# Banded attention with group norm: scores and weighted sums laid over eight array places, with a new order of the work of a pair

### What is the reference?

```python
g = group_norm(x)                      # 32 groups, over all rows and tokens of an image
q, k, v = split(g @ w_in.T + b_in)     # 4 heads of 64 channels
s = einsum('bhid,bhjd->bhij', q, k) / sqrt(64)
s = where(abs(i - j) <= 16, s, -inf)   # a band of 16 to either side, within a row
o = einsum('bhij,bhjd->bhid', softmax(s), v)
out = x + o @ w_out.T + b_out          # all in float32
```

### What does the change do?

The two rows of a pair are laid out each with its own margin. Scores are made one head at a time: 64 rows and 32 columns of the array, with the two rows of the pair in opposite row halves, so that eight products in a row have eight places; q_apart with its zeros is gone, and each copy of q and k is made in pieces, the second row's halves of the lanes swapped. Sums of the second row take the other column half, and the halves that come out swapped are met by a copy of w_out with its halves swapped. ps_o and ps_y become one tensor of four banks that both use in turn. The sums of the last two pairs keep four places. TensorE's order becomes v, scores, output product, q, sums, k. VectorE adds y between the two subtractions of the peaks, and makes the low part of o after the divisions. GpSimd's subtraction for the low part of x waits, from the fourth pair on, for the division. The number of small filler products at the start of the statistics goes from 15 to 65.

```diff
-WARM_END, EVEN_UP, WARM_BEFORE = 3, 15, 12
+WARM_END, EVEN_UP, WARM_BEFORE = 3, 65, 12
...
-        xT = sb("xT", [P, 2, 2, KH, HALO + RING + LINE], F32R)
-        q_apart = sb("q_apart", [P, KH, NB, 2, QB])
-        k_sb = sb("k_sb", [P, KH, RING])
+        xT = sb("xT", [P, 2, 2, KH, TOGETHER, HALO + SEQ], F32R)
+        q_sb = sb("q_sb", [P, KH, RING])
+        k_sb = sb("k_sb", [P, KH, HALO + RING + HALO])
...
-        ps_o = psum("ps_o", [P, KH, RING])
-        ps_y = psum("ps_y", [P, TOGETHER, RING])
+        ps_oy = psum("ps_oy", [P, KH + TOGETHER, RING])
+        ps_o, ps_y = ps_oy[:, 0:KH], ps_oy[:, KH:KH + TOGETHER]
...
+        def head_lanes(s, e):
+            return slice(D * (e ^ s), D * ((e ^ s) + 1))
...
             def scores(t):
-                for n in range(NB):
-                    for m in range(KH):
-                        o = ring[2 * QB * m:2 * QB * (m + 1), KS.start + n // HB]
-                        first = KB * (n % HB)
-                        last = mm(o[:, first:first + KB], q_apart[:, m, n].rearrange("p e i -> p (e i)"),
-                                  window(k_sb[:, m], QB * n, KB))
+                for i in range(HB):
+                    for s in range(TOGETHER):
+                        first = QB * (HB * s + i)
+                        for h in range(HEADS):
+                            m, lanes = h // 2, head_lanes(s, h % 2)
+                            last = mm(ring[QB * h:QB * (h + 1), KS.start + s, KB * i:KB * (i + 1)],
+                                      q_sb[lanes, m, first:first + QB], k_sb[lanes, m, first:first + KB])
...
+            ROW_KEYS = (*range(0, HB, 2), *range(1, HB, 2))
+            def weigh(o, t, s, m, h, c, opens=True, closes=True):
+                lanes = slice(QB * h, QB * (h + 1))
+                probs = probT[lanes, t % 2, HB * KB * s:HB * KB * (s + 1)]
+                return mm(window(o[D * c:D * (c + 1)], (QB * (m - 1)) % SEQ, 2 * QB),
+                          v_sb[lanes, t % 2, HB * s + m], window(probs, (KB * m - QB) % (HB * KB), KB),
+                          start=opens and m == ROW_KEYS[0], stop=closes and m == ROW_KEYS[-1])
+            def weigh_rows(t):
+                pe.wait_ge(p_turned, TOGETHER * (t + 1))
+                if t >= 1:
+                    pe.wait_ge(y_kept, TOGETHER * t)
+                for m in ROW_KEYS:
+                    for s in range(TOGETHER):
+                        for h in range(HEADS):
+                            last = weigh(ps_oy[:, KH * s + h // 2, 0:SEQ], t, s, m, h, (h + s) % 2)
+                last.then_inc(o_done, 1)
...
             for t in range(LAST):
                 project_v(t)
+                scores(t)
                 if t >= 2:
                     project_out(t - 2)
-                scores(t)
+                project_q(t + 1)
                 if t >= 1:
-                    weigh_pair(t - 1)
-                project_q(t + 1)
+                    weigh_rows(t - 1)
                 project_k(t + 1)
...
             def keep_k(t, m):
-                act.activation(k_sb[:, m], ring[:, KS.start + m], ACT.Identity,
-                               bias=b_in[:, KH + m:KH + m + 1]).then_inc(k_kept, 1)
+                bias = b_in[:, KH + m:KH + m + 1]
+                act.activation(k_sb[:, m, HALO:HALO + SEQ], ring[:, KS.start + m, 0:SEQ], ACT.Identity, bias=bias)
+                for e in range(2):
+                    lanes = slice(D * e, D * (e + 1))
+                    last = act.activation(k_sb[head_lanes(1, e), m, HALO + SEQ:HALO + RING],
+                                          ring[lanes, KS.start + m, SEQ:RING], ACT.Identity, bias=bias[lanes])
+                last.then_inc(k_kept, 1)
...
             def keep_q(t, m):
-                for e in range(2 if t >= 1 else 1):
-                    lanes = slice(D * e, D * (e + 1))
-                    last = act.activation(q_apart[lanes, m, :, e],
-                                          ring[lanes, QV.start + m].rearrange("p (a b) -> p a b", b=QB),
+                if t >= 1:
+                    act.activation(q_sb[:, m, 0:SEQ], ring[:, QV.start + m, 0:SEQ],
+                                   ACT.Identity, bias=bq[:, m:m + 1], scale=QSCALE)
+                for s, e in ((1, 0), (1, 1)) if t >= 1 else ((0, 0), (1, 0)):
+                    lanes, row = slice(D * e, D * (e + 1)), slice(SEQ * s, SEQ * (s + 1))
+                    last = act.activation(q_sb[head_lanes(s, e), m, row], ring[lanes, QV.start + m, row],
                                           ACT.Identity, bias=bq[lanes, m:m + 1], scale=QSCALE)
...
                 pool.wait_ge(xhi_made, t + 1)
-                pool.tensor_tensor(xT[:, h, 1, :, tokens], x_centred[:], xT[:, h, 0, :, tokens].bitcast(F32),
-                                   ALU.subtract).then_inc(xlo_made, 1)
+                if t >= 3:
+                    pool.wait_ge(p_made, TOGETHER * (t - 1))
+                pool.tensor_tensor(low[:, :, TOKENS], x_centred[:].rearrange("p k (s c) -> p (k s) c", s=TOGETHER),
+                                   high[:, :, TOKENS].bitcast(F32), ALU.subtract).then_inc(xlo_made, 1)
...
                 turn_v(t)
-                if t >= 2:
-                    keep_y(t - 2)
                 if t == 0:
                     lower_by_rows(t)
                 else:
                     mask_scores(t)
                     find_peaks(t)
+                    lower_scores(t, 0)
+                    if t >= 2:
+                        keep_y(t - 2)
+                    lower_scores(t, 1)
+                for s in range(TOGETHER):
+                    divide_exps(t, s)
                 if t >= 1:
                     o_low(t - 1)
-                for s in range(TOGETHER):
-                    divide_exps(t, s)
```

More of the change, by code:

```diff
@@ L68, in banded_attention @@
     HALO = BAND
-    LINE = 16
+    TOKENS, KEYS = slice(HALO, HALO + SEQ), slice(0, SEQ)
     GS = C // GROUPS
@@ L199, in banded_attention @@
         x_centred = sb("x_centred", [P, KH, RING])
+        wo_hi_other = sb("wo_hi_other", [P, KH, C], F32R)
+        wo_lo_other = sb("wo_lo_other", [P, KH, C], F32R)
         ring = psum("ring", [P, 2 * KH, RING])
-        ps_o = psum("ps_o", [P, KH, RING])
-        ps_y = psum("ps_y", [P, TOGETHER, RING])
+        ps_oy = psum("ps_oy", [P, KH + TOGETHER, RING])
+        ps_o, ps_y = ps_oy[:, 0:KH], ps_oy[:, KH:KH + TOGETHER]
         ps_bias = ps_y[:, 0, 0:C]
@@ L248, in banded_attention @@
         wo_split = sem("wo_split")
+        wo_other_in = sem("wo_other_in")
         bq_made = sem("bq_made")
@@ L267, in banded_attention @@
         v_turned = sem("v_turned")
-        apart_cleared = sem("apart_cleared")
+        margins_cleared = sem("margins_cleared")
         s_done = sem("s_done")
@@ L310, in last_weighed, with o_by_rows @@
             return (ring[:, QV], ps_o)[s][:, :, 0:SEQ]
+        def o_by_rows(t):
+            if t == LAST - 1:
+                return ps_o, heads_out(t)[:, 0], heads_out(t)[:, 1]
+            hi, lo = (oT[:, part].rearrange("p k (s q) -> p s k q", s=TOGETHER) for part in range(2))
+            return ps_oy[:, :, 0:SEQ].rearrange("p (s k) q -> p s k q", s=TOGETHER), hi, lo
         def heads_out(t):
-            return xT[:, 0, :, :, HALO:HALO + RING] if t == LAST - 1 else oT[:]
+            spare = xT[:, 0].rearrange("p h k s c -> p h k (s c)")
+            return spare[:, :, :, 0:RING] if t == LAST - 1 else oT[:]
         def projected(t, u, n):
@@ L407, in store, with turn_over_w_out @@
                 sp.dma_start(out_pairs[:, t], residual_of(t)).then_inc(y_out, 16)
+            def turn_over_w_out():
+                sp.wait_ge(wo_high_made, 1)
+                sp.wait_ge(wo_split, 1)
+                for src, dst in ((wo_hi, wo_hi_other), (wo_lo, wo_lo_other)):
+                    sp.dma_start(dst[0:D].bitcast(F32), src[D:2 * D].bitcast(F32)).then_inc(wo_other_in, 16)
+                    sp.dma_start(dst[D:2 * D].bitcast(F32), src[0:D].bitcast(F32)).then_inc(wo_other_in, 16)
             for t in range(LAST):
                 load_residual(t)
+                if t == 1:
+                    turn_over_w_out()
                 if t == LAST - 1:
@@ L533, in three, with by_rows @@
                 return mm(o, l_lo, r_hi, start=False, stop=k == KH - 1)
+            def by_rows(ap):
+                return ap.rearrange("p (s c) -> p s c", s=TOGETHER)
             def turned_product(t, bank, m, tokens):
@@ L538, in turned_product @@
                 for k in range(KH):
-                    last = three(ring[:, bank], w_hi[:, k, cols], w_lo[:, k, cols],
-                                 xT[:, h, 0, k, tokens], xT[:, h, 1, k, tokens], k)
+                    last = three(by_rows(ring[:, bank]), w_hi[:, k, cols], w_lo[:, k, cols],
+                                 xT[:, h, 0, k, :, tokens], xT[:, h, 1, k, :, tokens], k)
                 return last
@@ L546, in part @@
                 def part(keys, w, h, start=False, done=None):
```

(107 more changed lines are left out.)

### What did one profiled run look like?

One profiled execution on the slowest core, in us unless ns is written; L12 is line 12 of the kernel. 1 busy time (PEld: TensorE's weight loads), 2 busy tenths in 40 slices (PEclk: granted clock), 3 DMA queues, 4 the chain that ended last, 5 costly groups with the idle time before them and its releaser, 6 DMA issues.

```text
span 371.3 us, 11063 instructions; the slowest of 8 cores (369.2 to 371.3 us)
## 1 busy us (share of the span) xinstructions
PE 311.0 (84%) x4370; PEld 265.6 (72%) x4370; DVE 275.7 (74%) x522; ACT 202.7 (55%) x425; POOL 144.1 (39%) x111
## 2 busy tenths in 40 slices
PE   0086635137979999999999999999999999999997
PEld 0074434125967778988889888898888988889886
DVE  0097668599777898877686876868768687788895
ACT  0099999698437556365362643626346173460660
POOL 1010010010013997827447283562936639253011
PEclk9999975556798999999999999999999999999999
DMA  7999999999980310404133040441404314061006
GB/s 188 324 342 362 342 332 346 316 331 333 333 264 19 101 58 2 104 14 116 45 72 98 20 116 25 93 90 28 115 4 114 77 42 114 3 171 56 7 4 171
DMA packets 23075, 52.82 MB, mean 142 GB/s; under 512 B 1136, under 2 KB 18288, under 8 KB 22256
## 3 DMA queue, kind: packets, MB, share of 16 engines
q1 hardware_dynamic: 23024, 52.12, 46.8%
HBM read 43.72 MB, written 8.39 MB: 140 GB/s over the span
## 4 chain that ended last, share of the span: by engine, by line
PE 64%; DMA 16%; issue 8%; DVE 5%; SPq 3%; ACT 3%; DVEq 0%; ACTq 0%
PE ring L436 44%; DMA stat_ring<-in_x_rest 11%; PE ps_y L436 11%; PE ps_o L436 8%; DMA unit_mine<-in_unit 5%; SPq L387 3%; PE ring L453 1%; ACT x_raw L752 1%; ACT w_lo L768 1%; DVE prob L1208 1%; DVE v_sb L1169 1%; DVE total L1204 1%; DVE probT L1215 0%; DVE peak L1133 0%; DVE score L1128 0%
## 5 line engine op out<-in xcount | busy, mean ns | idle before, releaser
L436 PE MATMUL ring<-xT,w_hi 128*128 128x512 f32 x384 | 122.5, 403 | 0.2 <-DVE v_sb L1169 0.2
L436 PEld LDWEIGHTS ring<-xT,w_hi 128*128 128x128 f32 x384 | 70.1, 189 | 20.9 <-issue 4.8
L1025 DVE BATCH_NORM_STATS2 lane_stat<-stat_ring 128x6 f32<-128x256 f32 (+1 forms) x214 | 60.1, 365 | 33.0 <-DMA stat_ring<-in_x_own 20.3
L436 PE MATMUL ring<-xT,w_lo 128*128 128x512 f32 x192 | 75.0, 397 | 0.0
L956 POOL TENSOR_TENSOR xT<-x_centred,xT 128x1024 fp32r<-128x1024 f32 x15 | 35.9, 2396 | 79.7 <-ACT xT L793 79.1
L848 ACT ACTIVATE oT<-ps_o 128x1024 fp32r<-128x1024 f32 x14 | 14.4, 1028 | 81.3 <-PE ps_o L436 81.3
L952 POOL TENSOR_SCALAR x_centred<-x_raw,neg_mean 128x512 f32<-128x512 f32 x30 | 54.7, 1830 | 5.6 <-DVE xT L1099 5.6
L819 ACT ACTIVATE q_apart<-ring,bq 64x512 f32<-64x512 f32 x62 | 42.1, 681 | 2.1 <-PE ring L436 1.4
L453 PE MATMUL ring<-unit_mine,stat_ring 128*128 128x128 f32 x128 | 20.9, 301 | 25.9 <-DMA unit_mine<-in_unit 18.8
L436 PE MATMUL ps_y<-wo_hi,oT 128*128 128x256 f32 x224 | 42.6, 282 | 0.0
L436 PEld LDWEIGHTS ring<-xT,w_lo 128*128 128x128 f32 x192 | 36.1, 188 | 8.8 <-issue 0.3
(11 more groups left out here) (123 smaller groups left out, 449.7 us busy)
## 6 DMA issues: line engine op xcount, KB each, us to landing
stat_ring<-in_x_rest SPq DMA_DIRECT2D x3, 4096.0 KB, 24.3
stat_ring<-in_x_own SPq DMA_DIRECT2D x2, 4096.0 KB, 22.6
x_raw<-in_x_own SPq DMA_DIRECT2D x16, 512.0 KB, 6.3
out<-x_raw SPq DMA_DIRECT2D x13, 512.0 KB
stat_ring<-in_x_rest SPq DMA_DIRECT2D x3, 2048.0 KB, 22.2
stat_ring<-in_x_rest SPq DMA_DIRECT2D x12, 512.0 KB, 22.5
out<-x_raw SPq DMA_DIRECT2D x5, 256.0 KB
w_in<-in_w_in_t SPq DMA_DIRECT2D x1, 512.0 KB, 13.7
```

Source lines behind the costliest of these rows:

```text
L436: return pe.matmul(o, l, r, start=start, stop=stop)
L1025: last = dve.bn_stats(lane_stat[:, u, g].rearrange("p e s -> p (e s)"), slot(piece)[:, :, first:first + GS])
```

### How fast was the old version?

| what | us |
|---|---|
| median of 3 runs | 374.93 (373.0 to 375.64) |
| profiled execution: span of its slowest core | 371.3 (all cores 369.2 to 371.3) |
| busy in it: TensorE, VectorE, ScalarE, GpSimd | 311.0 (84%), 275.7 (74%), 202.7 (55%), 144.1 (39%) |
| chain that ended last: PE, DMA, issue, DVE | 64%, 16%, 8%, 5% |

### What was expected?

From about 230 us on, TensorE alone was taken to bound the kernel. Shorter scores and sums were to save 18 to 29 us, with 1 to 2 us of new waits allowed: likeliest 23 us saved, 351 us, range 344 to 366.

### What happened to the run time?

Change in run time: +2.2%.

The changed kernel takes 382.31 us (median of 4 runs, 380.75 to 382.55) where the kernel before takes 374.28 (373.0 to 375.64): 1.022 times as long, with a 95% interval of 1.018 to 1.026. 351 us had been forecast.

The account below looks back on a forecast made before the run.

Parts of the forecast that it names:

- The place in the array is the limit, 1.0 to 1.4 us for a pair's scores and as much for its sums: TensorE's scores and sums: eight places instead of two and four cut each phase from 2.02 us, saving 0.6 to 1.0.
- Fifteen scores and fourteen sums save 18 to 29 us: TensorE over all pairs: fifteen or sixteen scores and fourteen sums, 0.6 to 1.0 us saved each, give 18 to 29 us.
- ScalarE's copies still fit, 1 to 2 us of waits at start and end: ScalarE's q and k copies: about 1.4 us more a pair, fitting 14 us; 1 to 2 us of new waits allowed.
- A record cannot issue faster than 15.8 ns, and so nothing is saved: Rival, TensorE's scores: 128 records still take 2.02 us, copies make it 376 us; no chance of its own given.

### Why was the prediction wrong?

**Main cause.** The change made the pair faster and then starved TensorE of instructions. Its instructions are loaded in pieces of 16 KB, which hold up to 128 records (a record is one weight load with its matmul). With 128 records of scores in 1.43 us, every second pair has a piece that is used up before the next has landed, and TensorE stands still for 1.2 to 2.1 us. On the slowest core eight such gaps add up to 13.2 us. That it is the position in the stream is shown by two kernels with the scores back on two places and the sums on eight, which differ only in 42 small filler products far ahead: 375 us without such gaps, 405 us with a gap in nearly every pair. With 50 fillers fewer the changed kernel itself took 389 us, its gaps moved by the same count; with half as many products, twice as wide, the gaps were gone and it took 356 us, of which 10 to 11 us are the shorter phases. Without gaps the changed kernel would so have taken some 367 us, an estimate. That is about 7 us below the 374 of before, at the upper end of the forecast range of 344 to 366.

**"The place in the array is the limit, 1.0 to 1.4 us for a pair's scores and as much for its sums": near, but too low.** The scores fell from 2.02 to 1.43 us and the sums from 2.02 to 1.52, so a pair without a gap takes 14.56 us and not 15.66. The forecast had 0.6 to 1.0 us saved in each phase; 0.6 and 0.5 came, as the records start 11.2 and 11.9 ns apart, above the 7.9 ns that eight places would allow. With 128 moving columns in place of 64, so half the records and as many columns in all, a phase took 1.14 us: at eight places the number of products costs too, and no longer their columns alone.

**"Fifteen scores and fourteen sums save 18 to 29 us": the step that failed.** About 16 us were saved in the arithmetic (1.1 us times 15 pairs). The sum then took for granted that TensorE would always have its next instruction: it has no term for loading them, and that cost 13.2 us of standing still. The profile of before had a line that points at this, 35 loads of instructions, 0.57 MB in all, for 4370 records, and the diff doubles the records of the scores. The two were not read together: 1024 records more of scores, in phases that hold a whole load's worth in 1.5 us.

**"ScalarE's copies still fit, 1 to 2 us of waits at start and end": too little.** In the steady pairs they fit: twelve copies of 0.47 us, 5.7 us a pair, stand where six of 0.68 took 4.1, so 1.6 more and not 1.4, and ScalarE was busy 58.0 of 95 us where it had been 43.6. But between the first two scores TensorE waited 3.7 us more than before, in part for VectorE and 1.29 us for k, and 2.52 us for k at the last scores. In both places a GpSimd operation lay over a VectorE subtraction, which took 2.38 and 2.87 us and not 0.69. With the later GpSimd operation held back that wait for k fell to 0.90 us, though the kernel's time did not fall measurably; the earlier one was not tried. The Trainium skill says the same of such a pair, in "SBUF — State Buffer", section "SBUF: two separate sides": a VectorE operation with two SBUF inputs and a GpSimd operation that reads SBUF take the shared port pair in turn and not together. The trace agrees: the subtraction ended 0.55 us behind the end of the GpSimd operation, at 350.92 and 350.37 us.

**Not forecast: the clock.** The granted clock fell to 0.50 (1.2 GHz) for 3.4, 3.4 and 6.8 us on the slowest core, each time behind idle time of TensorE of 1.7 to 2.5 us. 24 output products took 4.46 us in one of these stretches and 3.07 outside. At half speed the 13.6 us cost up to 6.8.

Together: 16 saved, less 13.2 of gaps, up to 6.8 of clock and 6.2 of waits, makes up to 10.2 us slower; the profiled spans differ by 9.7. How the clock's share splits between the gaps and the waits was not tried.

**"A record cannot issue faster than 15.8 ns, and so nothing is saved": the rival was wrong too.** Records started 11.2 and 11.9 ns apart. The time ended on its side, but by another mechanism.

The Trainium skill describes the loading in "Runtime: NRT & Kernel Launch", section "Instruction fetch mechanics": blocks of 16 KiB, 256 instructions, the next fetched while the current one runs, at a cost that is "mostly hidden". The trace agrees on the size (43 loads of 0.70 MB, a product record being a weight load and a matmul). It differs on the cost: no such gap in the kernel before, 13.2 us of them on the slowest core after the change, and the measurement decides.

### What carries over to other kernels?

When a change splits products into more and smaller ones, count the records as well as the columns: divide the bytes on the instruction queue by its loads, and ask how long the fastest stretch of one load's length runs. Here about 7 us for 128 records was safe, and stretches with nearly all of them in one fast phase stopped TensorE for 1.2 to 2.1 us. Such a gap stands as "issue" inside a run of equal products where the program has no wait, 1.2 to 1.6 us behind the landing of a 16 KB load, and it moves when instructions are added far ahead, so a change in their number anywhere can cost or give back tens of us.

### What did the runs show of the hardware that was not expected?

- In all 26 gaps between 160 and 345 us on the slowest cores of three kernels (the changed one, the same with 50 fillers fewer, the slow one of the two with scores on two places), the 16 KB load of instructions took 0.88 to 1.86 us on the queue, and TensorE went on 1.21 to 1.63 us after it had landed, 2.2 to 3.2 us from the start of the load.
- Over eight places, records of 64 columns start 11.2 ns apart (scores, 32 weight columns) and 11.9 ns (sums, 64 weight columns); records of 128 columns start about 18 ns apart. The Trainium skill, in "TensorE: Matmul & The Clock Gate", section "Measured speedup vs the span model", has about 4 ns of issue for each further tile. These phases, in which each product also loads its weights, come nowhere near it, with 11.2 ns at best.
- Behind gaps of 1.7 us the clock sometimes stayed at 1.00 and sometimes fell to 0.50 (after 171.0 but not after 234.1 or 265.2 us), and in the 405 us kernel it fell behind one of 1.4 us. Cores of one kernel end up to 5 us apart: with the GpSimd addition held back, the core with 17.1 us at half clock ended at 379.7 us, the six with 6.8 us at 374.6 to 375.8.
